# A masked deformable convolution with residual on one core: samples beyond a window redone image by image instead of four images at once, and a last pass with twelve buffers instead of five

## What was changed

- The second stage goes image by image. `far_rank` now numbers 8 x 32 units and `far_order` numbers the images that have any. An image without one is passed over by one branch; an image with one loads only its 32 channels, builds a table of its own (a quarter of the size, in SBUF as a whole, by 256 transposes straight from the padded image, evictions shared by VectorE and ScalarE, eight stores) and then runs the loop over its 32 units. A unit gathers 4 rows x 9 taps, all into separate buffers. There is no meeting of the engines between table and loop.
- The last pass has twelve buffers, five where they were and seven in the room of the padded image. The first five loads are issued after the second stage, followed by the loads of the statistics, followed by the loads of the other seven. At tile j the store is issued, then SyncE waits for the store of tile j-4 and reloads that buffer with tile j+8.

```diff
 TC = 4
 GB = 4
-FB = 5
+FB = 12
+FE = 5
+FLAG = 4
 SCALE = HD ** -0.5
...
@@ -122,8 +121,8 @@
         y_dram = nc.dram_tensor("y_dram", (B, C, HW), F32).ap()
         xn_dram = nc.dram_tensor("xn_dram", (B, C, (H + 2) * PADW), F32).ap()
         st_dram = nc.dram_tensor("st_dram", (B, C, NB, NU * 6), F32).ap()
-        x_table = nc.dram_tensor("x_table", (NB, H, W * 2 * C), F32).ap()
-        x_entries = x_table.rearrange("n y (x f) -> (n y x) f", f=2 * C)
+        x_table = nc.dram_tensor("x_table", (H, W * 2 * C), F32).ap()
+        x_entries = x_table.rearrange("y (x f) -> (y x) f", f=2 * C)
...
         f4 = f3 + 1024
-        xre2 = big[:, f4:f4 + FB * 1024].rearrange("p (u k) -> p u k", u=FB)
-        o1 = big[:, f4 + FB * 1024:f4 + 2 * FB * 1024].rearrange("p (u k) -> p u k", u=FB)
+        slots = [f4 + u * 2048 for u in range(FE)] + [u * 2048 for u in range(FB - FE)]
+        xre2 = [big[:, at_:at_ + 1024] for at_ in slots]
+        o1 = [big[:, at_ + 1024:at_ + 2048] for at_ in slots]
 
         cst = sb("cst", [P, NCONST])
         wgt = sb("wgt", [P, NWEIGHT])
...
@@ -310,25 +307,24 @@
                 if other != e:
                     eng.wait_ge(done[other], stage[e])
 
-        def far_units(eng, turn, body):
-
-            with eng.Fori(0, NUF) as i:
-                rank = eng.value_load(far_rank[0:1, bass.ds(i, 1)], min_val=0, max_val=NUF)
-                with eng.If(rank > 0):
-                    body(i, eng.value_load(far_rank[0:1, bass.ds(i, 1)], min_val=1, max_val=NUF))
+        def far_image(eng, e, m, turn, table, body):
+
+
+
+            order = eng.value_load(far_order[0:1, m:m + 1], min_val=0, max_val=B)
+            with eng.If(order > 0):
+                o = eng.value_load(far_order[0:1, m:m + 1], min_val=1, max_val=B)
+                table(m, o)
+                with eng.Fori(0, NUF) as i:
+                    rank = eng.value_load(far_rank[0:1, bass.ds(i + m * NUF, 1)], min_val=0, max_val=B * NUF)
+                    with eng.If(rank > 0):
+                        body(m, i, eng.value_load(far_rank[0:1, bass.ds(i + m * NUF, 1)], min_val=1, max_val=B * NUF))
+                    eng.sem_inc(turn, 1)
+                eng.drain().then_inc(image_done[e], 1)
+                for other in ENG:
+                    if other != e:
+                        eng.wait_ge(image_done[other], o)
                 eng.sem_inc(turn, 1)
-
-        def far_table(eng, turn, chunk, before=None):
-
-            count = eng.value_load(far_rank[0:1, NUF:NUF + 1], min_val=0, max_val=NUF)
-            with eng.If(count > 0):
-                if before:
-                    before()
-                chunk(0, 0, first=True)
-                chunk(1, 1, first=True)
-                with eng.Fori(1, W // XF // 2) as i:
-                    for u in range(2):
-                        chunk(i * 2 + u, u)
             eng.sem_inc(turn, 1)
...
@@ -518,53 +514,52 @@
             def again(k):
 
                 g, q, u = k // (HW // 1024), k % (HW // 1024), k % FB
-                sp.dma_start(xre2[:, u], y_g[g, :, q * 1024:(q + 1) * 1024]).then_inc(y_loaded[u], 16)
-                sp.dma_start(o1[:, u], x1_g[g, :, q * 1024:(q + 1) * 1024]).then_inc(y_loaded[u], 16)
-
...
-
-                def load_pad():
-
-                    sp.dma_start(fpad[:, 2:H + 2].rearrange("p r q -> p (r q)"), xn_g[g, :, xn_rows]).then_inc(fpad_in[g], 16)
-                    sp.wait_ge(fpad_in[g], 16)
-
-                def chunk(n, u, first=False):
-                    sp.wait_ge(xtab_ready[g], n * XF + (XF + HEAD))
+                sp.dma_start(xre2[u], y_g[g, :, q * 1024:(q + 1) * 1024]).then_inc(y_loaded[u], 16)
+                sp.dma_start(o1[u], x1_g[g, :, q * 1024:(q + 1) * 1024]).then_inc(y_loaded[u], 16)
+
+            meet(sp, "sp")
+
+            def table(m, o):
+
+                for k in range(NB):
+                    sp.dma_start(fpad[:, 2 + k * SR:2 + (k + 1) * SR].rearrange("p r q -> p (r q)"),
+                                 xn_dram[m, :, (k * SR + 1) * PADW:((k + 1) * SR + 1) * PADW]).then_inc(fpad_in, 16)
+                for k in range(W // XF // 2):
+                    sp.wait_ge(xtab_dve, o * (W // XF // 2) + k)
+                    sp.wait_ge(xtab_act, o * (W // XF // 2) + k)
                     sp.sem_inc(sp_turn, 1)
-                    sp.dma_start(x_table[:, :, bass.ds(n * (XF * 2 * C), XF * 2 * C)].rearrange("n y k -> y n k"),
-                                 xtab[:, u].rearrange("p (n k) -> p n k", n=NB)).then_inc(xtab_stored[g][u], 16)
-                    if not first:
-                        sp.wait_ge(xtab_stored[g][u], (n - u) * 8 + 16)
-                        sp.sem_inc(sp_turn, 1)
-
-                far_table(sp, sp_turn, chunk, load_pad)
-                meet(sp, "sp")
-
-                def body(i, rank):
-                    sp.wait_ge(f_stat[g], rank)
-                    sp.sem_inc(sp_turn, 1)
-                    sp.dma_start(y_g[g, :, bass.ds(i * UN, UN)], fy).then_inc(f_stored[g], 16)
-                    sp.dma_start(st_g[g, :, bass.ds(i * 6, 6)], fst).then_inc(f_stored[g], 16)
-                    sp.wait_ge(f_stored[g], rank * 32)
-                    sp.sem_inc(f_done[g], 1)
-
-                sp.sem_inc(f_done[g], 1)
-                far_units(sp, sp_turn, body)
-                meet(sp, "sp")
+                    n = 2 * XF * 2 * C
+                    sp.dma_start(x_table[:, k * n:(k + 1) * n], xtab[:, k * n:(k + 1) * n]).then_inc(xtab_stored, 16)
+                sp.wait_ge(xtab_stored, o * (16 * (W // XF // 2)))
+                sp.sem_inc(sp_turn, 1)
+
+            def body(m, i, rank):
+
+                sp.wait_ge(f_stat, rank)
+                sp.sem_inc(sp_turn, 1)
+                sp.dma_start(y_dram[m, :, bass.ds(i * UN, UN)], fy).then_inc(f_stored, 16)
+                sp.dma_start(st_dram[m].rearrange("c s k -> c (s k)")[:, bass.ds(i * 6, 6)], fst).then_inc(f_stored, 16)
+                sp.wait_ge(f_stored, rank * 32)
+                sp.sem_inc(f_done, 1)
+
+            sp.sem_inc(f_done, 1)
+            for m in range(B):
+                far_image(sp, "sp", m, sp_turn, table, body)
+            for k in range(FE):
+                again(k)
+            meet(sp, "sp")
             for g in range(G):
                 sp.dma_start(st2[:, g].rearrange("p n k -> p (n k)"), st_g[g]).then_inc(st_loaded, 16)
+            for k in range(FE, FB):
+                again(k)
             sp.wait_ge(st_loaded, 32)
             meet(sp, "sp")
             meet(sp, "sp")
-            for k in range(FB, G * HW // 1024 + FB):
-                j = k - FB
+            for j in range(G * HW // 1024):
                 sp.wait_ge(out_ready, j + 1)
-                sp.dma_start(out_g[j // 16, :, j % 16 * 1024:(j % 16 + 1) * 1024], o1[:, j % FB]).then_inc(out_stored[j % FB], 16)
-                if k < G * HW // 1024:
+                sp.dma_start(out_g[j // 16, :, j % 16 * 1024:(j % 16 + 1) * 1024], o1[j % FB]).then_inc(out_stored[j % FB], 16)
+                k = j - FLAG + FB
+                if j >= FLAG and k < G * HW // 1024:
                     sp.wait_ge(out_stored[k % FB], 16 * (k // FB))
                     again(k)
             for u in range(FB):
...
+            def table(m, o):
+
+                pool.wait_ge(xtab_stored, o * (16 * (W // XF // 2)))
+                pool.sem_inc(pool_turn, 1)
+
+            def body(m, i, rank):
+
+                pool.wait_ge(f_idx, rank)
+                pool.sem_inc(pool_turn, 1)
+                for r in range(TS):
+                    for k in range(K2):
+                        pool.indirect_dma_start(xg[:, r, k, :], None, x_entries,
+                                                bass.IndirectOffsetOnAxis(ap=xidx[:, r * K2 + k:r * K2 + k + 1], axis=0))\
+                            .then_inc(f_gath[r], 16)
+                for r in range(TS):
+                    pool.wait_ge(f_gath[r], rank * (K2 * 16))
                     pool.sem_inc(pool_turn, 1)
-                    for r in range(TS):
-                        if r >= 2:
-                            pool.wait_ge(f_used[g], rank * TS + (r - 2))
-                            pool.sem_inc(pool_turn, 1)
-                        for s in range(NR):
-                            pool.indirect_dma_start(xg[:, r % 2, s, :], None, x_entries,
...
+            def table(m, o):
+
+                for k in range(1, W // XF, 2):
+                    act.wait_ge(xtab_mm, o * (W // XF) + k)
+                    act.activation(xtab[:, k * CH:(k + 1) * CH], ps[:, 4 + k % 4, :], ACT.Copy).then_inc(xtab_act, 1)
+
+            def body(m, i, rank):
+
+                act.wait_ge(f_cof, rank)
+                act.activation(fof, ps[0:C, 0, :], ACT.Identity, bias=w("bof")[0:C], scale=c("isoff")[0:C])
+                act.activation(fsig, ps[0:C, 0, :], ACT.Tanh, bias=half_bom[0:C, 0:1], scale=0.5).then_inc(f_ev, 1)
+                act.wait_ge(f_dist, rank)
```

(249 more changed lines are left out.)

149 lines of the change are left out of this document (19 added, 130 removed).

## The computation

```python
def _deform_conv(x, w_off, b_off, w, b):
    off = conv(x, w_off) + b_off               # 27 channels: 9 taps x (dy, dx), 9 masks
    o1, o2, m = jnp.split(off, 3, axis=1)
    offset = jnp.concatenate([o1, o2], axis=1).reshape(B, K * K, 2, H, W_)
    mask = jax.nn.sigmoid(m)
    ...
    val = v00 * (1 - wy_) * (1 - wx_) + v01 * (1 - wy_) * wx_ + v10 * wy_ * (1 - wx_) + v11 * wy_ * wx_
    val = val * mask[:, None]                  # four neighbours of every sample, bilinear
    out = jnp.einsum('bckhw,ock->bohw', val, w.reshape(CHO, CHI, K * K))
    return out + b[None, :, None, None]
...
    y = _deform_conv(x, w_off, b_off, w, b)
    mean, var = y.mean(axis=(0, 2, 3)), y.var(axis=(0, 2, 3))
    yhat = (y - mean) * jax.lax.rsqrt(var + EPS)
    return jax.nn.relu(yhat * gamma + beta)
...
    x = x + attention(_gn(x))
    x = x + _L1_conv_ref(_gn(x))
```

## Baseline

| what | value |
|---|---|
| time, median of 3 | 6722.69 us (6720.87 to 6727.55) |
| time of the profiled execution | 6717.48 us |
| its span | 6715.7 us |
| busy PE / DVE / ACT / POOL | 68% / 64% / 39% / 65% |
| mean granted TensorE clock | 0.822 |
| DMA, mean over the span | 60 GB/s |
| second stage and last pass | from about 6030 us to the end |

### One profiled run, no edit

The page is one execution under the profiler, slowest core; times in us unless marked ns, Lnnn a source line. Parts: engine busy times, 40 slices in busy tenths (PEclk is TensorE's granted clock), DMA queues, the critical chain, the costliest instruction groups (busy, mean ns, idle before and its releaser), DMA issues.

```text
span 6715.7 us, 154502 instructions
## 1 busy us (share of the span) xinstructions
PE 4596.3 (68%) x62102; PEld 2578.5 (38%) x62103; DVE 4302.0 (64%) x5672; ACT 2602.4 (39%) x4591; POOL 4392.9 (65%) x4258
## 2 busy tenths in 40 slices
PE   2344368877887788887888888888878888872100
PEld 2222234444444444444444444444444444442000
DVE  3544467777777777777777777777777775542121
ACT  1111134444444444444444444444444444541001
POOL 2777777777777777777777777777777772000520
PEclk8556579998999799988998898889889898996555
DMA  3122122212221222221222222222211111104127
GB/s 109 28 57 58 30 62 61 60 39 66 54 61 45 65 48 61 51 65 45 60 51 65 48 60 51 58 50 61 57 43 45 36 36 47 28 15 179 42 64 227
DMA packets 343036, 400.88 MB, mean 60 GB/s; under 512 B 78808, under 2 KB 214872, under 8 KB 340952
## 3 DMA queue, kind: packets, MB, share of 16 engines
q1 hardware_dynamic: 206680, 247.23, 12.4%
q0 software_dynamic: 135680, 143.93, 10.0%
HBM read 236.91 MB, written 152.38 MB: 58 GB/s over the span
## 4 chain that ended last, share of the span: by engine, by line
PE 39%; DVE 17%; POOL 16%; issue 10%; DVEq 6%; DMA 6%; ACT 5%; PEldq 1%; SPq 1%; ACTq 0%; PEld 0%; POOLq 0%
POOL big L590 13%; PE ps L1436 10%; PE ps L1458 6%; PE ps L1467 5%; PE ps L1481 4%; PE ps L1341 3%; PE ps L1372 2%; POOL big L611 2%; DVEq L1026 2%; ACT big L723 2%; PE ps L1492 2%; PE ps L1422 2%; DVE big L1055 2%; DVE big L1025 2%; ACT big L742 2%
## 5 line engine op out<-in xcount | busy, mean ns | idle before, releaser
L590 POOL DMA_INDIRECT big<-kv_table,big x4096 | 4242.9, 1036 | 1353.8 <-issue 1244.2
L1436 PE MATMUL ps<-big,cst 32*64 32x256 f32 x18432 | 937.2, 420 | 292.0 <-ACT big L723 140.0
L1055 DVE TENSOR_TENSOR big<-big,ps 128x512 f32<-128x512 f32 x1152 | 722.9, 683 | 571.5 <-PE ps L1436 561.2
L723 ACT ACTIVATE big<-ps 128x512 f32<-128x512 f32 x1152 | 606.8, 597 | 986.5 <-PE ps L1436 980.4
L1436 PEld LDWEIGHTS ps<-big,cst 32*64 32x64 f32 x18432 | 513.1, 143 | 812.2 <-issue 759.6
L1458 PE MATMUL ps<-big,wgt 128*128 128x512 f32 x1026 | 635.3, 710 | 0.4 <-issue 0.4
L673 ACT ACTIVATE big<-big 128x1024 f32<-128x1024 f32 x256 | 270.6, 1057 | 914.2 <-DVE big L1019 914.1
L1467 PE MATMUL ps<-big,wgt 128*128 128x512 f32 x1152 | 535.3, 612 | 26.2 <-DVE gm L895 22.3
L989 DVE TENSOR_TENSOR big<-big 128x1024 f32<-128x1024 f32 x256 | 314.0, 1226 | 353.7 <-DMA big<-kv_table,big 334.0
L1382 PE MATMUL ps<-cst,big 128*128 128x128 f32 x2048 | 333.0, 316 | 224.0 <-ACT big L673 223.9
L1481 PE MATMUL ps<-big 64*32 64x144 f32 x16384 | 393.5, 325 | 117.8 <-DVE big L1064 72.8
(11 more groups left out here) (153 smaller groups left out, 6502.4 us busy)
## 6 DMA issues: line engine op xcount, KB each, us to landing
kv_table<-big SPq DMA_DIRECT2D x64, 1024.0 KB, 6.8
big<-kv_table,big POOLq DMA_INDIRECT x4096
big<-x SPq DMA_DIRECT2D x128, 256.0 KB
xn_dram<-big SPq DMA_DIRECT2D x8, 2112.0 KB
y_dram<-big SPq DMA_DIRECT2D x65, 256.0 KB, 2.0
x_dram<-big SPq DMA_DIRECT2D x64, 256.0 KB
big<-y_dram SPq DMA_DIRECT2D x32, 512.0 KB, 4.3
big<-x_dram SPq DMA_DIRECT2D x32, 512.0 KB, 5.5
```

What stands on the lines that cost most here:

```text
L590: pool.indirect_dma_start(gat[:, n % GB, s, :], None, kv_entries[m % 2], bass.IndirectOffsetOnAxis(ap=idx[:, j * NS + s:j * NS + s + 1], a ...
L723: act.activation(wide[:, r], ps[:, bank["wide", e * KG + r], :], ACT.Copy).then_inc(wide_ev, 1)
L1055: dve.tensor_tensor(samp.rearrange("p (b m k) s -> p m b k s", b=NB, m=KG)[:, r, b:b + 2, k], wide[:, r].rearrange("p (b s) -> p b s", b=2 ...
L1436: ins = pe.matmul(ps[a * 64:(a + 1) * 64, bank[name, e * KG + r], b * NQ * PP:(b + 1) * NQ * PP] .rearrange("p (q s) -> p q s", s=PP), c(n ...
```

## Forecast, written ahead of the run

Latency, not an engine, was taken to bound the 690 us behind the main stage, the only part to change. The terms -38-66-3-144-12-70 gave -333 us, so 6722.7 becomes 6390 us, range 6345 to 6440.

## Timing with the edit

Change in run time: -5.0%.

The changed kernel takes 6388.58 us (median of 4, 6383.83 to 6397.55) against 6723.9 us for the kernel before beside it: ratio 0.9503, interval 0.9486 to 0.9519. The prediction said 6390 us in 6345 to 6440.

What follows compares the result with a forecast made beforehand.

Steps and rivals of the forecast that it cites:

- The gathers: Far unit's gathers in the second stage: 144 in 192 us, 1.3 each; 36 would take 48, a gain of 144 us.
- The last pass: Final stretch of 215 us: with eight loads ahead DMA should be the bound, 126 to 153 us, taken as 145: -70.
- The statistics' load: Last pass: this load queues behind five tile loads, about 13 us, but DMA works meanwhile.
- The load and table of the far image: Second group's end in the second stage: one image's load (6 us) and 256 transposes (38 us) remain: -66 us.
- all seven jumps: Second stage: seven images without a far unit are passed over by one branch each, about 11 us.
- the first group: Second stage's images without far unit: 55 us empty loop replaced by about 11 us of branches, ranking adds 6: -38.
- The offsets of the unit: Second stage, from the far unit's matmuls to its first gather: 20 us become 17, a gain of 3 us.
- the passing of images: Second stage: the empty loop's 55 us give way to seven branches, about 11 us, plus 6 for ranking: -38.
- the walk to the unit: Second stage's loop, 6211 to 6233 us, up to the far unit: it stays as it was.
- The risk that was named: Far samples in all four images of that unit: table, empty loop and gathers paid four times, 6900 us; slower: 0.02.

## Review

### Why the prediction was right, and which of its terms were off

**The cause.** The kernel became 335 us faster (6723.9 to 6388.6 us) because two series of short waits behind the main stage were cut: gathers that GpSimd issues one after another, and a last pass whose every reload waited for the store just issued. In the profiled executions the first is worth 146 us, the second 86 us. Another 98 us come from no longer running an empty loop over a group of images without work, from a table of one image instead of four, and from tile loads that no longer stand ahead of the padded image's load; these 98 us are read from the two profiles, and no run puts them back one by one.

**The gathers: right.** The prediction divided 192 us by 144 gathers, 1.33 us each, and took off 108 of them: 144 us; the profile shows 145.7 us. With only the count cut from 144 to 36 in the kernel before, leaving out the samples of three images, 6733.9 became 6594.2 us, 134 to 140 us. A gather takes 0.94 us on GpSimd and the next starts 0.30 us later, whether the table holds one image or four, so 108 of them are 135 us. The other 11 us are three gathers that took 4.6 to 4.7 us in the kernel before, each while VectorE multiplied a row's samples by their weights for 5 us; with a quarter of the samples the multiplication takes 1.36 us, and the gathers beside it took 1.0 to 1.1 us. The prediction's 1.33 us held both in one mean, and it came out because both fell away together.

**The last pass: right in mechanism, the size of the bound was off.** The prediction took DMA as the bound once loads run ahead, at 308 to 400 GB/s, and assumed 145 us from the stage's end to the kernel's end; it was 129.5 us, so 86 us fell away and not 70. The 308 came from dividing 225 GB/s by the busy share of 0.73. With the queue kept full the same transfers ran at 406 GB/s at a share of 1.02, and a tile of 1.57 MB took 3.76 us, which is 418 GB/s. The peak worked out from a busy share read while the queue drains in every turn came out a quarter too low. The prediction also put half of a tile's 7 us down to the wait for its own store; SyncE waited 5.7 us in each of the 27 turns (154.7 us in all), because the store landed behind the reload issued ahead of it.

**What in the pass gains.** It is above all the lag of the wait, and much less the number of buffers. With twelve buffers but the wait for the store just issued the kernel took 6451.6 us, DMA moved 219 GB/s and SyncE stood 115.9 us behind stores. With five buffers and the wait for the store of two turns ago it took 6403.1 us at 413 GB/s. With five buffers and the own store's wait it took 6486.2 us. So under the own store's wait seven more buffers gave 35 us, as seven reloads less had to wait, and a wait two turns old gave 83 us with no buffer more. Beside a lagging wait the other seven buffers bring 14 us by the medians and 5 us by the ratios to the kernel before, because more is loaded before the norm's scale is known; against the runs' spread this is not well resolved. The statistics' load did queue behind the tile loads, as the prediction said: from its issue to the first tile's ReLU it took 19.8 us instead of 11.1 us, and DMA worked at 0.95 meanwhile.

**The load and table of the far image: the mis-sized step.** The prediction gave 6 us for the load and 38 us for 256 transposes, and a gain of 66 us from there; the gain was 48.9 us. Three terms stand behind it, and some 2 us lie in where the stretch is cut. The load took 14.5 us: 32 partitions take 207 GB/s at a DMA share of 1.02, where the load of 128 partitions ran at 441 GB/s. The Trainium skill's page "SBUF — State Buffer", section "Door 1: The DMA port swizzle", says that partitions 0 to 31 reach 8 of the 16 DMA ports; by that rule the rate halves, and the trace agrees (207 against 441 GB/s). The transposes took 31.0 us, 7 less than assumed. And TensorE stood still for 13.9 us between the landing and its first transpose, a term that the prediction didn't have at all.

**That stall is the price of long straight-line code in branches.** Each of the eight images has its own block on TensorE, with 256 transposes, and seven blocks are jumped over. In the two branches over the images behind the far one TensorE's sequencer was held 4.0 and 7.6 us. With 32 transposes in a block instead of 256, leaving out seven eighths of the table, the stall was 2.4 us, and the 4.8 us for which the stage's last meeting waited for TensorE were gone. The Trainium skill's page "Runtime: NRT & Kernel Launch", section "Instruction fetch mechanics", says that a taken branch to a target outside of the fetched window must wait for the fetch. The trace agrees: the time stands at the branch, it went with the length of the code, and in these 14 us DMA moved nothing but five packets of kind instruction, 16 KB each; the view doesn't say that they were TensorE's. The prediction had all seven jumps at 11 us together. That fits SyncE, which took 7.4 us for five; two of TensorE's took 11.6 us. From the end of the ranking on VectorE to its first transpose TensorE took 36.5 us, of which 22.6 us lay beside SyncE's own steps and the load. The stretch from the statistics to the load's issue still gained 48.8 us against the 38 predicted for the first group, since ranking the second group and issuing ten early loads ahead of its padded images fell away there too.

**The offsets of the unit: a wrong sign.** The prediction had 20 us become 17; it became 23.4 us. The part behind the matmuls shrank from 9.8 to 7.7 us, but the unit's 18 matmuls took 15.7 us instead of 10.3 us. They ran at a granted clock of 0.50, the lower of the two levels (1.2 GHz), for their whole length, after 13.5 us of idle time. Before, after 26.5 us of idle time, the first of them started 0.85 us apart and those from about 5 us on 0.43 us apart, with a granted clock of 0.77 in the mean.

**What cancelled.** The load and table came out 17 us short, the offsets 6 us; the passing of images, the pass and the walk to the unit were 11, 16 and 5 us better than predicted, and the main stage of this execution was 8 us longer. That the prediction's sum of -333 us meets the -333.6 us of the profiles is luck: 31 us of misses one way and 32 us the other cancelled.

**The risk that was named** was that all four images of the group have far samples, with the table and the loop paid four times. The trace shows one load of a padded image and 36 gathers: one image has the only far unit.

### What to carry to other kernels

A store and reload on the same queue should not wait for each other in the same turn: wait for a store two or more turns old before adding buffers, and look whether the DMA share reaches 1 while the wait lasts. Where work is rare and chosen at run time, count how often each engine passes over it and how long the code is that it jumps over; a loop that did nothing for 32 turns held VectorE, with the meetings around it, for 55 us here. Read a bandwidth bound from a stretch in which the queue was full, and for the same number of partitions.

### What was not expected of the hardware

- TensorE was busy for 30.8 of 31.0 us with back-to-back transposes of 32 partitions by 128 columns against a 32-column identity, and its granted clock stayed at 0.50; the transposes of 128 x 128 in the kernel before, busy 49.9 of 81 us, had 0.73 in the mean, which lies between the two levels.
- A load to 32 partitions moved 207 GB/s while the DMA share read 1.02; a share of 1 does not mean that the full rate is reached. In the last pass the same share went with 406 GB/s.
- A store of 512 KB took 6.4 us to land with twelve buffers when SyncE waited for it at once, and 14.8 us with a wait four turns old; the kernel with the slower landings is 63 us faster. With five buffers and a wait two turns old it took 6.3 us, and DMA still moved 413 GB/s.
- Three gathers took 4.6 to 4.7 us instead of 0.94 us, each beside one multiplication of 128 x 4608 on VectorE.
- TensorE's stall ahead of the transposes fell from 13.9 to 2.4 us when its blocks held 32 transposes instead of 256, and one branch over a block with 256 of them held it for up to 7.6 us.
